# Four edits joined in a four-layer attention kernel: weights of the first mixture by tile, a reordered key mask, table loads, and transposes in the last attention

## The edit

Four edits are joined. Gate and up weights of the first mixture are no longer loaded whole: SyncE reads each tile's expert number and brings that expert's two matrices (256 KB each) into a ring of three. They are the stationary operand, so the product comes out transposed, and TensorE's transposes and ScalarE's copies of it go; the second mixture keeps them. The second mixture's down weights get a buffer of their own and are loaded at the start. VectorE computes the tiles' expert numbers ahead of the scatter's row numbers. GpSimd waits for the layer norm's output before it masks the keys. Activations on a scratch column are put where ScalarE changes its function table. In the last attention, the spreading and the products with the 0/1 matrix are replaced by VectorE transposes of 32x32 blocks and four TensorE transposes a batch.

```diff
-        g1_sb = sb("g1_sb", [P, E1, F1])
-        u1_sb = sb("u1_sb", [P, E1, F1])
+        g1_ring = sb("g1_ring", [P, WR, F1])
+        u1_ring = sb("u1_ring", [P, WR, F1])
...
-        d2_sb = d1_sb[:, :, 0:3, :]
+        d2_sb = sb("d2_sb", [P, E2, 3, D])
...
-        a3 = region([P, NT, D])
+        a3 = region([P, 2 * B, HD, 2, HEADS])
...
-        spread = region([P, TPB, HD, HEADS, 8])
-        regroup = sb("regroup_sb", [P, HD * P])
-
-        f1qT, f2qT = (u1_sb[:, E1 - 1, F1 // 2 * i:F1 // 2 * i + F1 // 2].bitcast(BF16)
-                      .rearrange("p (c d) -> p c d", c=4) for i in range(2))
+        aR = region([P, B, 2, 2 * D])
...
-        A3_BANK = (5, 1)
-
-        def spread_tile(eng, b, t):
-
-            return eng.tensor_tensor(spread[:, t, :, :, :],
-                                     a3[:, TPB * b + t, :].rearrange("p (h e) -> p e h", h=HEADS).unsqueeze(3)
-                                     .to_broadcast([P, HD, HEADS, 8]),
-                                     w("mask16").unsqueeze(1).unsqueeze(1).to_broadcast([P, HD, HEADS, 8]),
-                                     ALU.mult)
+        A3_BANK = (5, 6), (7, 0)
...
-            sp.dma_start(g1_sb[:, :, :], gate1).then_inc(sem("g1_in"), 16)
-            sp.dma_start(u1_sb[:, :, :], up1).then_inc(sem("u1_in"), 16)
             sp.dma_start(d1_sb[:, :, :, :], down1).then_inc(sem("d1_in"), 16)
             sp.dma_start(g2_sb[:, :, :], gate2).then_inc(sem("g2_in"), 16)
             sp.dma_start(u2_sb[:, :, :], up2).then_inc(sem("u2_in"), 16)
+            sp.dma_start(d2_sb[:, :, :, :], down2).then_inc(sem("d2_in"), 16)
 
             sp.wait_ge(sem("zeros"), 1)
             for k in range(2):
                 sp.dma_start(token_rows[k][0:1, :], zeros[:, :]).then_inc(sem("zeroed"), 16)
-            sp.dma_start(regroup[:, :], regroup_in).then_inc(sem("regroup_in"), 16)
...
+            def weights_in():
+                sp.wait_ge(sem("tile_expert"), 1)
+                for s in range(TILES1):
+                    e = nc.values_load(tile_expert[0:1, s:s + 1], (mybir.EngineType.SP,), min_val=0, max_val=7,
+                                       skip_runtime_bounds_check_because="a count from 1 to 8, less one")
+                    if s >= WR:
+                        sp.wait_ge(sem("up_ps"), s - WR + 1)
+                    for ring, weights in ((g1_ring, gate1), (u1_ring, up1)):
+                        sp.dma_start(ring[:, s % WR, :],
+                                     weights[:, bass.ds(e, 1), :].rearrange("p a f -> p (a f)"))\
+                            .then_inc(sem(f"weights{s % WR}"), 16)
+
             tokens_out(0)
-            sp.wait_ge(sem("moe_down"), TILES1)
-            sp.dma_start(d2_sb, down2).then_inc(sem("d2_in"), 16)
+            weights_in()
             results_in(0, TILES1)
...
+            pool.wait_ge(sem("y"), 2 * NT)
             for g in range(2):
                 pool.wait_ge(sem("kf"), g + 1)
...
-                    for b in range(B):
-                        pool.wait_ge(sem("a3"), b + 1)
-                        if b:
-                            pool.wait_ge(sem("spread_used"), TPB)
-                        spread_tile(pool, b, TPB - 1).then_inc(sem("spread_last"), 1)
...
-                    for j, (m, done) in enumerate(((gw, "gate_ps"), (uw, "up_ps"))):
-                        mm(bank[4 + 2 * odd + j][:, 0:F], xslT[:, odd, :],
-                           m[:, bass.ds(e, 1), :].rearrange("p a f -> p (a f)")).then_inc(sem(done), 1)
+                    if k == 0:
+                        pe.wait_ge(sem(f"weights{s % WR}"), 32 * (s // WR + 1))
+                        for j, (ring, done) in enumerate(((g1_ring, "gate_ps"), (u1_ring, "up_ps"))):
+                            for c in range(FC):
+                                ins = mm(bank[4 + 2 * odd + j][:, c * P:c * P + P],
+                                         ring[:, s % WR, c * P:c * P + P], xslT[:, odd, :])
+                            ins.then_inc(sem(done), 1)
+                    else:
+                        for j, (m, done) in enumerate(((g2_sb, "gate_ps"), (u2_sb, "up_ps"))):
+                            mm(bank[4 + 2 * odd + j][:, 0:F], xslT[:, odd, :],
+                               m[:, bass.ds(e, 1), :].rearrange("p a f -> p (a f)")).then_inc(sem(done), 1)
 
                 def turn(s, odd):
                     pe.wait_ge(sem("hh"), s + (s0 + 1))
                     if s >= 2:
-                        pe.wait_ge(sem("hT"), s + (s0 - 1))
+                        pe.wait_ge(sem("hT"), s - 1)
                     for c in range(FC):
                         m = min(P, F - c * P)
                         ins = pe.transpose(bank[2 + odd][0:m, c * P:c * P + P], hh[:, odd, c * P:c * P + m], ident)
                     ins.then_inc(sem("hT_ps"), 1)
 
                 def down(s, odd, e):
-                    pe.wait_ge(sem("hT"), s + (s0 + 1))
+                    if k == 0:
+                        pe.wait_ge(sem("hh"), s + 1)
+                    else:
+                        pe.wait_ge(sem("hT"), s + 1)
                     if s >= 1:
                         pe.wait_ge(sem("ysl"), s + s0)
+                    turned_h = hh if k == 0 else hT
                     for c in range(FC):
                         m = min(P, F - c * P)
-                        ins = mm(bank[1][:, 0:D], hT[0:m, odd, c * P:c * P + P],
+                        ins = mm(bank[1][:, 0:D], turned_h[0:m, odd, c * P:c * P + P],
                                  dw[0:m, bass.ds(e, 1), c, :].rearrange("p a d -> p (a d)"),
                                  start=c == 0, stop=c == FC - 1)
                     ins.then_inc(sem("moe_down"), 1)
...
-                    if 1 <= s <= n:
-                        turn(s - 1, 1 - odd)
-                    if s >= 2:
-                        down(s - 2, odd, experts[s - 2])
+                    if k == 0:
+                        if s >= 1:
+                            down(s - 1, 1 - odd, experts[s - 1])
+                    else:
+                        if 1 <= s <= n:
+                            turn(s - 1, 1 - odd)
+                        if s >= 2:
+                            down(s - 2, odd, experts[s - 2])
...
-                pe.wait_ge(sem("regroup_in"), 16)
-
-                def regrouped(b, t):
-                    if t < TPB - 1:
-                        pe.wait_ge(sem("spread"), (TPB - 1) * b + t + 1)
-                    else:
-                        pe.wait_ge(sem("spread_last"), b + 1)
-                    rows_ps = bank[3 + b][:, :].rearrange("p (h t a) -> p t h a", h=HEADS, t=TPB)
-                    for e in range(HD):
-                        ins = mm(rows_ps[:, t, :, :], regroup[:, e * P:e * P + P], spread[:, t, e, :, :],
-                                 start=t == 0 and e == 0, stop=t == TPB - 1 and e == HD - 1)
-                    ins.then_inc(sem("spread_used"), 1)
-
                 pe.wait_ge(sem("kvb"), 1)
                 for b in range(B):
                     pe.wait_ge(sem("q3"), b + 1)
                     for t in range(TPB):
                         ins = pe.transpose(bank[3 + b][:, t * P:t * P + P], q3[:, TPB * b + t, :], ident)
                     ins.then_inc(sem("q3T_ps"), 1)
-                    if b == 1:
-                        regrouped(0, 0)
-                        pe.wait_ge(sem("q3"), B)
                     pe.wait_ge(sem("q3T"), b + 1)
                     for t in range(TPB):
 
-                        ins = mm(bank[A3_BANK[b] + t // 2][:, (t % 2) * 256:(t % 2) * 256 + D + HEADS],
+                        ins = mm(bank[A3_BANK[b][t // 2]][:, (t % 2) * 256:(t % 2) * 256 + D + HEADS],
                                  q3T[:, b, t * P:t * P + P], kvb[:, b, :])
                     ins.then_inc(sem("a3_ps"), 1)
 
+                def regrouped(b):
+                    pe.wait_ge(sem("a3"), b + 1)
+                    turned = bank[3 + b][:, :].rearrange("p (h i j k r) -> p i r k j h", h=HEADS, i=2, j=2, k=4)
+                    for i in range(2):
+                        for r in range(2):
+                            ins = pe.transpose(turned[:, i, r, :, :, :], aR[:, b, i, r * D:r * D + D], ident)
+                    ins.then_inc(sem("a3T_ps"), 1)
+
                 def dense(b):
...
-                for t in range(1, TPB):
-                    regrouped(0, t)
-                regrouped(1, 0)
+                regrouped(0)
                 dense(0)
-                for t in range(1, TPB):
-                    regrouped(1, t)
+                regrouped(1)
                 dense(1)
...
+            def table_set(i, func):
+
+                act.activation(tableset[:, i:i + 1], eps5[:, 0:1], func)
...
+                table_set(1 + k, ACT.Silu)
...
+                    table_set(3, ACT.Exp)
                     prep3()
...
-                    act.wait_ge(sem("spread_used"), TPB * (b + 1))
+                    act.wait_ge(sem("a3T_ps"), b + 1)
```

(75 more changed lines are left out.)

## The computation

```python
# first mixture: T tokens, H=128, F=512, 8 experts, two choices each
logits = x @ router_w.T + router_b
topv, topi = top_k(logits, 2)
gates = softmax(topv)
for e in range(8):
    w = sum(gates * (topi == e), axis=-1)
    h = silu(x @ gate_w[e].T) * (x @ up_w[e].T)
    out += (h @ down_w[e].T) * w
# last attention: 16 heads of depth 8, keys and values from the context
q = relu(layernorm(x @ wq)) + 1e-6          # k likewise, v normalised
kv = einsum('bhnd,bhne->bhde', k, v)
z = 1 / (einsum('bhnd,bhd->bhn', q, k.sum(-2)) + 1e-6)
att = einsum('bhnd,bhde,bhn->bhne', q, kv, z)   # (b, h, n, e)
att = att.reshape(b, -1, 128)               # heads are not put back beside each other
out = layernorm(att @ dense_w + dense_b)
```

## The kernel as it stood

| | us |
|---|---|
| median of three runs | 432.98 (432.27 to 433.0) |
| profiled execution, time | 433.19 |
| its span in the trace | 431.4 |
| TensorE busy | 307.7 (71%) |
| VectorE busy | 256.8 (60%) |
| ScalarE busy | 163.6 (38%) |
| GpSimd busy | 163.2 (38%) |

### Profiler output for the unedited kernel

How to read it: one execution, slowest core, us unless ns; L and a number is a source line. 1 busy time by engine, 2 the same in 40 slices (tenths; PEclk the granted TensorE clock), 3 DMA queues, 4 the chain that set the end, 5 groups by cost and what they waited for, 6 DMA issues and landing times.

```text
span 431.4 us, 6318 instructions
## 1 busy us (share of the span) xinstructions
PE 307.7 (71%) x2053; PEld 218.2 (51%) x2053; DVE 256.8 (60%) x748; ACT 163.6 (38%) x362; POOL 163.2 (38%) x185
## 2 busy tenths in 40 slices
PE   3961948998752979999941999773598915697443
PEld 2541424776641456666741467663376714596212
DVE  2579283999576244454327699856133335766886
ACT  2420512888310434444410388720354502200162
POOL 1448050333312247666321434430557623722202
PEclk9995766999855899999995699955699975699565
DMA  8993000000030002112142000000211220000001
GB/s 272 436 424 134 2 0 0 2 2 3 9 89 12 26 19 51 44 43 44 31 165 99 0 2 2 2 24 24 38 30 51 52 67 0 0 2 1 0 2 49
DMA packets 12691, 24.29 MB, mean 56 GB/s; under 512 B 1714, under 2 KB 9908, under 8 KB 11892
## 3 DMA queue, kind: packets, MB, share of 16 engines
q1 hardware_dynamic: 10228, 18.90, 11.9%
q0 software_dynamic: 2432, 4.99, 4.9%
HBM read 19.29 MB, written 4.59 MB: 55 GB/s over the span
## 4 chain that ended last, share of the span: by engine, by line
PE 46%; DVE 27%; issue 8%; DMA 8%; POOL 6%; ACT 5%; SPq 0%; DVEq 0%; POOLq 0%; ACTq 0%
PE bank L497 37%; DVE arena L1245 5%; DVE mx L1351 4%; DVE y L1265 4%; DMA arena<-token_rows,row_from 3%; PE bank L515 3%; PE bank L823 3%; POOL result_rows L441 2%; DVE stats L1256 2%; DMA result_rows<-arena,row_to 2%; POOL arena L426 2%; DMA x<-x_in 2%; PE bank L684 1%; ACT yT L998 1%; DMA arena<-result_rows 1%
## 5 line engine op out<-in xcount | busy, mean ns | idle before, releaser
L1245 DVE TENSOR_TENSOR arena<-arena,bank 128x512 f32<-128x512 f32 (+1 forms) x38 | 23.6, 621 | 53.2 <-PE bank L497 52.2
L515 PE MATMUL bank<-pack_a_sb,y 128*128 128x128 f32 x64 | 17.3, 416 | 51.7 <-DVE y L1265 49.6
L426 POOL DMA_INDIRECT arena<-token_rows,row_from x38 | 37.0, 974 | 38.6 <-DVE row_from L1484 27.6
L405 POOL TENSOR_TENSOR arena<-arena 128x512 f16<-128x512 f32 (+1 forms) x32 | 28.6, 916 | 60.7 <-ACT arena L1096 60.7
L441 POOL DMA_INDIRECT result_rows<-arena,row_to x38 | 37.6, 990 | 32.6 <-DVE arena L1512 27.6
L497 PE MATMUL bank<-kblk,arena 128*128 128x385 f32 (+3 forms) x112 | 41.8, 519 | 1.6 <-ACT arena L1065 0.9
L497 PE MATMUL bank<-u_sb,arena 128*128 (+1 forms) x108 | 40.0, 482 | 3.2 <-DVE arena L1737 3.2
L998 ACT ACTIVATE yT<-bank 128x512 f32<-128x512 f32 x16 | 9.6, 598 | 81.5 <-PE bank L515 81.5
L515 PEld LDWEIGHTS bank<-pack_a_sb,y 128*128 128x128 f32 x64 | 11.3, 184 | 57.3 <-issue 41.3
L497 PE MATMUL bank<-g_sb,arena 128*128 x76 | 37.3, 573 | 2.0 <-ACT arena L1140 1.8
L497 PE MATMUL bank<-d_sb,arena 128*128 (+1 forms) x274 | 37.1, 276 | 1.5 <-DVE arena L1512 1.4
(11 more groups left out here) (266 smaller groups left out, 624.2 us busy)
## 6 DMA issues: line engine op xcount, KB each, us to landing
g_sb<-gate SPq DMA_DIRECT2D x1, 2048.0 KB, 16.2
u_sb<-up SPq DMA_DIRECT2D x1, 2048.0 KB, 19.7
d_sb<-down SPq DMA_DIRECT2D x1, 2048.0 KB, 23.9
token_rows<-y SPq DMA_DIRECT2D x6, 256.0 KB, 2.3
d_sb<-down SPq DMA_DIRECT2D x1, 1536.0 KB, 8.4
g_sb<-gate SPq DMA_DIRECT2D x1, 1408.0 KB, 26.7
u_sb<-up SPq DMA_DIRECT2D x1, 1408.0 KB, 29.6
pack_d_sb<-pack_d SPq DMA_DIRECT2D x1, 1175.0 KB, 11.1
```

Source lines behind the costliest of these rows:

```text
L405: pool.tensor_tensor(prT[:, t % 2, 1, c0 * P:c1 * P], prF[:, c0 * P:c1 * P], prT[:, t % 2, 0, c0 * P:c1 * P], ALU.subtract)\
L426: pool.indirect_dma_start(xsl[:, s % XR, :], None, token_rows[k], row_of(row_from, s))\
L515: ins = pe.transpose(ps[:, t * P:t * P + P], y[:, TPB * b + t, :], ident)
L1245: return dve.tensor_tensor(o, a, b, op)
```

## Timing with the edit

Change in run time: -6.6%.

The changed kernel takes 405.12 us (median of four runs, 404.95 to 405.34) where the kernel before, timed beside it, takes 432.99 us: a ratio of 0.934, with a 95% interval of 0.929 to 0.939. The profiled execution took 405.34 us, its span is 403.5 us. The 27.9 us between the two spans divide as follows; each stretch is bounded by an instruction or a landing that both traces show.

What follows compares the result with a forecast made beforehand. It priced four places on the chain that sets the end: 9.3 us before the second layer, 11.3 first mixture, 11 last attention, 0.4 table loads, in all 32, giving 401 us; it put 402 us, 80% range 396 to 410.

Steps and rivals of the forecast that it cites:

- first mixture: First mixture: pitch 5.8 us, drain 2 us and last scatter 4 us, less 0.5 us for the ring; gain 11.3 us.
- last attention: Last attention: 22.01 us of products on spread data become a few VectorE and TensorE transposes; estimated gain 11 us.
- its own sum of 32: Whole kernel: all gains total 32 us, giving 401 us; it put 402 us because some waiting for weights is likely.
- Masks and norms: Before the second layer: GpSimd's masks stretch four VectorE norms to 10.88 us; GpSimd can wait, hardly later; gain 9.3 us.
- Pitch of the first mixture: First mixture: transposes go, sixteen 128-column passes; tile falls from 3.16 to about 2.8 us, 16 tiles gain 5.8 us.
- the drain: End of the first mixture: loses a transposition, a copy and one step; gain 2 us.
- Last scatter: End of the first mixture: 6.26 us beside the second down weights' load, 2.24 without; load moves to start, gain 4 us.
- The ring: First mixture: the first ring load may cost 0.5 us at the start.
- its case for the other side: First mixture: tiles wait for weights, pitch 4.8 us, 23 tiles return all gains, about 434 us; chance of slower 0.02.
- The held gather of tile 6: First mixture: slower products and tile 6's gather hold the first seven tiles, so only 16 tiles gain.
- Table loads and start: ScalarE's moved table loads: gain under 1 us, taken as 0.4 us.

## Review

### Why the prediction was right

It forecast 402 us in a range of 396 to 410 and got 405.1 us. All parts moved the way they were forecast. Two sizes fell short by 5.8 us together: the first mixture's (7.6 us for 11.3) and the last attention's (8.9 for 11). That the miss came out at 3 us is in part luck: the forecast had held back 1 us from its own sum of 32, and 2.0 us came from the start of the program and two stretches that it had put at nothing or nearly so.

**The main cause.** Of the 27.9 us, 25.4 come from three edits, each on the path that sets the end. Keeping GpSimd's masks off VectorE's norms is worth 9.1 us (with that wait alone removed the kernel took 414.2 us instead of 405.1). Replacing the spread data and the 0/1 products in the last attention is worth 8.7 us (with the old form alone put back it took 413.9 us). The first mixture gained 7.6 us, the balance of 8.2 us for stationary weights (with the tokens stationary again it took 90.0 us instead of 81.8), 4.0 us for the scatter at its end, read from the traces, and 4.7 us lost with the ring of weights, which is what remains by difference. The rest, 1.4 us at the start and 1.0 us in other stretches, was not isolated; 0.8 of it, between the MLP and the first mixture, is no more than what the runs with GpSimd's wait differ by among themselves there (93.0 to 93.9 us).

**Masks and norms: forecast 9.3, measured 9.1 us.** The step was that four short VectorE operations last 10.88 us only because GpSimd's masks run beside them, and that GpSimd can wait without delaying anything. Both held: with the wait they take 1.75 us, without it 10.88 again, of which one operation alone lasts 10.02. The Trainium skill ("SBUF — State Buffer", section "Who interferes with whom") says that VectorE in its two-port modes, which a `tensor_scalar` can enter, contends with GpSimd for one shared pair of ports, and that whoever issues first holds it for the whole instruction. The trace agrees as to the kind of operation: the `tensor_scalar` was held, and a `tensor_tensor` with one input from PSUM ran beside the masks in its usual 0.69 us. But the one held here waited through all six mask instructions in a row, and not through one.

**Pitch of the first mixture: right.** The step was that eight passes of 128 columns cost what two of 512 do, so that removing the four transposes leaves 2.8 us of 3.16. The pitch is 2.79 us. With the tokens stationary again, on the same ring, it was 3.16 us and the mixture took 8.2 us longer; the forecast had 5.8 for the pitch and 2 for the drain. GpSimd, which took 2.6 us for a tile's scatter and gather, did not become the limit.

**Last scatter: right.** The forecast was 4 us from taking the second down weights out of the way. The scatter took 2.22 us where it had taken 6.26. No run put that load alone back.

**The ring: forecast 0.5 us, measured 3.1 to 4.7.** This is the term that was mis-sized, the larger of the two. The forecast asked only whether a tile's weights arrive in time, and they did: from 156 to 203 us TensorE was busy for 46.2 of 47 us, at a pitch of 2.79 us. So its case for the other side, each tile waiting for its weights until the pitch were 4.8 us, did not come about. (In the sum of that case, too, 26.2 us of other gains given back at 1.64 us a tile fit 16 tiles and not the 23 that it names.) The forecast overlooked that the ring's loads share the DMA engines with the gathers, two of which stand on the chain: the first took 4.13 us instead of 2.81, that of tile 6 3.59 instead of 2.57, while the DMA moved some 200 GB/s instead of 45. With the ring filled once and left alone these were 2.71 and 2.62 us and the mixture was 3.1 us shorter. The Trainium skill ("DMA: Bandwidth & Descriptors", section "Issuing engines are not separate DMA queues") says that transfers of all issuing engines run on the same 16 DMA engines and interleave; the trace agrees, with a median from issue to landing of 3.6 us for all 38 gathers against 2.6 before. The larger figure, 4.7 us, is a difference: with the tokens stationary again on the same ring the mixture took 0.6 us more than before, although its last scatter was 4.0 us shorter. Beside the gathers, that run's chain shows 1.4 us in the tile after the wait for tile 6, which follows; 0.7 us stay unplaced.

**The held gather of tile 6.** The forecast took the first seven tiles as held in place, and so without gain. That was right but incomplete. GpSimd's first scatter stands behind a short statistics job that waits for VectorE, and the gather of tile 6 behind that scatter. Counted from the issue of the first gather, tile 6 landed after 23.8 us before and after 26.1 in the changed kernel, because its gather was issued 1.3 us later and took 1.0 us longer. TensorE ran out of work after 21.6 and 22.6 us, so it waited 3.6 us instead of 2.2; after the wait the granted clock was 0.61 and the next tile's products took 4.44 us instead of 2.68. Before, the clock had stayed at 1.00 through the wait. Without the ring's traffic the wait was 2.6 us and the next tile as slow (4.35 us), so most of the longer wait is the traffic's, but the slow tile came without it too. With the statistics moved behind the ninth scatter wait and slow tile both went, and the kernel took 400.5 us, with the mixture 5.7 us shorter.

**Last attention: forecast 11, measured 8.9 us.** The step was that 22.01 us of products on spread data go and that the second batch's attention product and VectorE's tail of the first batch remain. That held. The size was an estimate whose working is not on record, and it says nothing of TensorE's clock. The 156 products, which followed each other without gaps, had begun at a granted clock of 0.50 and gone on at 0.98. Without them the clock fell and the short products that remain ran at 0.50, at 1.2 of 2.4 GHz: bias and dense product of the first batch were busy for 4.15 us in place of 2.28. With three added products in the gaps, work without use, the clock stayed at 1.00, the two took 2.28 us again and the stretch was 3.0 us shorter, which is the missing 2 us and a little more.

**Table loads and start: forecast 0.4, seen 1.4 us.** In the one profile of the kernel before, the second batch's first statistics started at 9.2 us, when its input had landed; in the seven profiles with the change they started at 6.4 to 8.0 us. In the traces of the kernel before and of the changed kernel the chain begins with that landing (7.50 us from issue, then 6.33) and holds no table load ahead of it, so what came sooner is the input and not a moved table load. Whether the smaller queue of loads did that stays open; it was not tried by itself.

### What to carry to other kernels

When an edit shortens one stage, follow the fixed events that the stage meets: here a gather held by an unrelated job, a wait of 2.2 us before and a cost of 5.7 us after. Weights brought during the loop are priced by what they do to the other transfers on the chain, not only by whether they arrive in time. When many small products are removed, price the products that are left at both levels of TensorE's clock, since the removed ones may have kept it up.

### What was unexpected of the hardware

Three products of 512 columns without use (1.0 to 1.5 us each), put into TensorE's gaps, were enough to keep its granted clock at 1.00 in the last attention, where it had fallen to 0.50 without them, and made the kernel faster by doing more. And VectorE did not get a turn between six separate GpSimd instructions: the second of its four normalisations lasted 10.02 us in both kernels that had the overlap, where the median was 0.3 to 0.4.
